# Four-state drives, DMA-built diagonals and one more GpSimd drive in a state-space layer

## The edit

B's diagonals are no longer masked by GpSimd after four broadcast loads: SyncE scatters four rows of B onto the diagonals of a zeroed DRAM area and loads that area as it is. From unit 1 on, passes 0 and 1, and passes 8 and 9, are driven by one GpSimd instruction of 2048 elements, whose B comes interleaved by four states (a DMA writes it so in DRAM before chunk 0 is loaded). GpSimd also takes the drive of pass 13 from VectorE, the first drives of the next unit stand at pass 13 in GpSimd's list (14 before), and two steps of ScalarE move by one pass.

```diff
--- before.py
+++ after.py
@@ -702,7 +702,7 @@
                                  scale=0.5).then_inc(self.tanh_ready, 1)
 
 
-def later_layers(nc, layer, x_res, consts, ffn_w, weights, b_dram, out_dram):
+def later_layers(nc, layer, x_res, consts, ffn_w, weights, b_dram, quad_dram, diag_dram, out_dram):
 
 
 
@@ -720,11 +720,13 @@
     NQ = len(LIFTED)
     QUAD_OF = {k + i: q for q, k in enumerate(LIFTED) for i in range(2)}
     GROUPS = sorted({k % NJ // 2 for k in LIFTED})
-    NG = len(GROUPS)
+    assert GROUPS == [0]
+    MIXED = (0, 8)
+    MIXED_CHUNKS = tuple(k // 2 for k in MIXED if k < NJ)
     READS = tuple(k for k in range(NI) if k not in QUAD_OF)
     NPR = len(READS)
-    POOL_DRIVES = (0, 1, 4, 5, 8, 9, 12)
-    POOL_PLAN = {0: (4,), 1: (5,), 6: (8, 9), 8: (12,), 14: (NI, NI + 1)}
+    POOL_DRIVES = (0, 1, 4, 5, 8, 9, 12, 13)
+    POOL_PLAN = {0: (4,), 1: (5,), 6: (8, 9), 8: (12,), 9: (13,), 13: (NI, NI + 1)}
     DVE_DRIVES = tuple(k for k in range(NI) if k not in POOL_DRIVES)
     NPD, NVD = len(POOL_DRIVES), len(DVE_DRIVES)
     FIRST_HALF = sum(k < NJ for k in DVE_DRIVES)
@@ -748,13 +750,12 @@
         d_diag = m.sb("d_diag", [P, DI, P])
         a_exp = m.sb("a_exp", [P, DI, NS])
         a_neg = m.sb("a_neg", [P, DI, NS])
-        same_t = m.sb("same_t", [P, TB])
 
         xt = m.sb("xt", [P, SU, SEQ + TAPS - 1])
         dt_ln1p = m.sb("dt_ln1p", [P, DI, UC])
         b_t = m.sb("b_t", [NS, UC])
         b_all = m.sb("b_all", [P, 2, NS, UC])
-        b_diag = m.sb("b_diag", [P, 2, NG, UC])
+        b_diag = m.sb("b_diag", [P, 2, UC])
         xc = m.sb("xc", [P, 2, DI, UC])
         z_gate = m.sb("z_gate", [P, NZ, DI, UC])
         delta = m.sb("delta", [P, 2, DI, UC])
@@ -782,10 +783,11 @@
         decay_ready, pool_driven, dve_driven, scanned, read_out, summed = (
             m.sem(n) for n in ("decay_ready", "pool_driven", "dve_driven", "scanned", "read_out", "summed"))
 
-        lifted, lift_copied, multiplied, diag_loaded, diag_ready = (
-            m.sem(n) for n in ("lifted", "lift_copied", "multiplied", "diag_loaded", "diag_ready"))
+        lifted, lift_copied, multiplied, zeros_stored, diag_stored, diag_loaded = (
+            m.sem(n) for n in ("lifted", "lift_copied", "multiplied", "zeros_stored", "diag_stored", "diag_loaded"))
 
         b_t_ready, b_saved = m.sem("b_t_ready"), m.sem("b_saved")
+        quad_stored = {c: m.sem(f"quad_stored{c}") for c in MIXED_CHUNKS}
         b_chunk = [m.sem(f"b_chunk{c}") for c in range(CHUNKS)]
 
         (xt_ready, z0_ready, z1_ready, z0_copied, z1_copied, c0_ready, c1_ready, xc_ready, gate_ready,
@@ -823,33 +825,53 @@
                 return states[:, k % NSC]
             return quad(k).rearrange("p (t a g) -> p a g t", a=2, g=GS)[:, k % 2]
 
-        def blocks(ap):
-
-            return ap.rearrange("p (b t) -> p b t", t=TB)
-
         @block.sync
         def _(sp):
+            def load_chunk(u, c):
+
+                slot = b_all[:, u % 2, c * CN:(c + 1) * CN, :]
+                if u > 0 and c in MIXED_CHUNKS:
+                    sp.wait_ge(quad_stored[c], 16 * u)
+                    sp.dma_start(slot.rearrange("p r c -> p (r c)"),
+                                 quad_dram[u % 2, MIXED_CHUNKS.index(c)].partition_broadcast(P)).then_inc(
+                                     b_chunk[c], 16)
+                else:
+                    sp.dma_start(slot, b_dram[u % 2, c * CN:(c + 1) * CN, :].partition_broadcast(P)).then_inc(
+                        b_chunk[c], 16)
+
             def spread_b(u):
 
                 sp.wait_ge(b_t_ready, u + 1)
                 for c in range(CHUNKS):
                     after(sp, b_chunk[c], 16 * u)
-                after(sp, diag_loaded, 16 * QN * NG * u)
+                after(sp, diag_loaded, 16 * u)
                 sp.dma_start(b_dram[u % 2], b_t[:]).then_inc(b_saved, 16)
                 sp.wait_ge(b_saved, 16 * (u + 1))
+                if u > 0:
+                    for c in MIXED_CHUNKS:
+                        sp.dma_start(quad_dram[u % 2, MIXED_CHUNKS.index(c)].rearrange("(t r) -> r t", r=CN),
+                                     b_dram[u % 2, c * CN:(c + 1) * CN, :],
+                                     allow_slow_non_contiguous=True).then_inc(quad_stored[c], 16)
                 if u == 1:
                     sp.wait_ge(ffn1.x_ready, NU)
                 if u >= 2:
                     sp.wait_ge(read_out, reads_to(u - 2, NI - 1))
                     sp.wait_ge(multiplied, NQ * TU * (u - 1))
                 for c in range(CHUNKS):
-                    sp.dma_start(b_all[:, u % 2, c * CN:(c + 1) * CN, :],
-                                 b_dram[u % 2, c * CN:(c + 1) * CN, :].partition_broadcast(P)).then_inc(b_chunk[c], 16)
-                for i, g in enumerate(GROUPS):
-                    for r in range(QN):
-                        sp.dma_start(b_diag[r:P:QN, u % 2, i, :],
-                                     b_dram[u % 2, QN * g + r, :].partition_broadcast(TB)).then_inc(diag_loaded, 16)
-
+                    load_chunk(u, c)
+                diagonal = diag_dram[u % 2].rearrange("(l x) -> l x", l=TB)[:, 0:QN * UC]
+                sp.dma_start(diagonal.rearrange("l (r b t) -> l r b t", r=QN, t=TB)[:, :, :, 0],
+                             b_dram[u % 2, 0:QN, :].rearrange("r (b l) -> l r b", l=TB),
+                             allow_slow_non_contiguous=True).then_inc(diag_stored, 16)
+                sp.wait_ge(diag_stored, 16 * (u + 1))
+                sp.dma_start(b_diag[:, u % 2, :],
+                             diag_dram[u % 2, 0:P * UC].rearrange("(p c) -> p c", p=P)).then_inc(diag_loaded, 16)
+
+            sp.wait_ge(zeros_ready, 1)
+            for par in range(2):
+                sp.dma_start(diag_dram[par, 0:P * UC].rearrange("(p c) -> p c", p=P),
+                             b_diag[:, 0, :]).then_inc(zeros_stored, 16)
+            sp.wait_ge(zeros_stored, 32)
             for u in range(NU):
                 spread_b(u)
             for u in range(NU):
@@ -865,22 +887,21 @@
                 after(pool, dx_copied, DI * (u - 1))
                 nc.gpsimd.tensor_tensor(dx[:, u % 2], delta[:, u % 2], xc[:, u % 2], ALU.mult).then_inc(dx_ready, 1)
 
-            def mask_b(u):
-
-                pool.wait_ge(w_tap_ready, 1)
-                pool.wait_ge(diag_loaded, 16 * QN * NG * (u + 1))
-                for i in range(NG):
-                    nc.gpsimd.tensor_tensor(blocks(b_diag[:, u % 2, i, :]), blocks(b_diag[:, u % 2, i, :]),
-                                            same_t[:].unsqueeze(1).broadcast_to([P, UC // TB, TB]),
-                                            ALU.mult).then_inc(diag_ready, 1)
-
             def drive(u, k):
                 h, j = divmod(k, NJ)
+                c = GS * j // CN
                 pool.wait_ge(dx_ready, u + 1)
-                pool.wait_ge(b_chunk[GS * j // CN], 16 * (u + 1))
+                pool.wait_ge(b_chunk[c], 16 * (u + 1))
                 await_slot(pool, u, k)
-                nc.gpsimd.tensor_tensor(pair(k), dx[:, u % 2, h, :].unsqueeze(1).broadcast_to([P, GS, UC]),
-                                        b_all[:, u % 2, GS * j:GS * (j + 1), :], ALU.mult).then_inc(pool_driven, 1)
+                if k in MIXED and u > 0:
+                    rows = b_all[:, u % 2, c * CN:(c + 1) * CN, :].rearrange("p r c -> p (r c)")
+                    nc.gpsimd.tensor_tensor(quad(k).rearrange("p (t r) -> p t r", r=QN),
+                                            dx[:, u % 2, h, :].unsqueeze(2).broadcast_to([P, UC, QN]),
+                                            rows.rearrange("p (t r) -> p t r", r=QN),
+                                            ALU.mult).then_inc(pool_driven, 2)
+                elif k - 1 not in MIXED or u == 0:
+                    nc.gpsimd.tensor_tensor(pair(k), dx[:, u % 2, h, :].unsqueeze(1).broadcast_to([P, GS, UC]),
+                                            b_all[:, u % 2, GS * j:GS * (j + 1), :], ALU.mult).then_inc(pool_driven, 1)
 
             def read(u, k):
                 j = k % NJ
@@ -889,6 +910,7 @@
                                         b_all[:, u % 2, GS * j:GS * (j + 1), :], ALU.mult).then_inc(read_out, 1)
 
             ffn1.gpsimd_zero(pool)
+            nc.gpsimd.memset(b_diag[:, 0, :], 0.0)
             nc.gpsimd.memset(xt[:, :, 0:TAPS - 1], 0.0).then_inc(zeros_ready, 1)
             for i in ffn1.steps:
                 ffn1.gpsimd_step(pool, i)
@@ -906,8 +928,6 @@
                             drive(u, d)
                         elif u + 1 < NU:
                             drive(u + 1, d - NI)
-                    if k == 1:
-                        mask_b(u)
                     if k == 4 and u + 2 < NU:
                         front.gpsimd_rstd(pool, u + 2)
                     if k == 11 and u + 1 < NU:
@@ -964,8 +984,6 @@
                 if i == 9:
                     for h in range(DI):
```

(16 more changed lines are left out.)

## What the kernel has to compute

```python
x = x + attn_a(_layernorm(x))
x = x + ffn(_layernorm(x))
x = x + attn_b(_layernorm(x))        # the state-space layer
x = x + ffn(_layernorm(x))

# attn_b, for each sequence
xc, z  = split(x @ W_in);  xc = silu(conv(xc) + conv_b)
B_ssm  = (xc @ W_xproj)[..., 16:]
delta  = softplus(xc @ W_dt + b_dt)
deltaA = exp(delta[..., None] * -exp(A_log))
dx     = delta * xc
def step(s, t):
    s = dA_t * s + dx_t[:, :, None] * B_t[:, None, :]
    y = einsum('bdn,bn->bd', s, B_t) + Dp * x_t
out = (y * silu(z)) @ W_out
```

## Baseline

| | us |
|---|---|
| median of 3 runs | 1229.48 |
| lowest, highest | 1228.9, 1232.27 |
| the profiled execution, its own time | 1228.36 |
| its span in the trace | 1226.7 |
| GpSimd (POOL) busy | 1101.9 (90%) |
| VectorE (DVE) busy | 1124.8 (92%) |
| TensorE (PE) busy | 1023.7 (83%) |
| ScalarE (ACT) busy | 870.4 (71%) |

### One profiled run, no edit

How to read it: one execution, slowest core, us unless ns; L and a number is a source line. 1 busy time by engine, 2 the same in 40 slices (tenths; PEclk the granted TensorE clock), 3 DMA queues, 4 the chain that set the end, 5 groups by cost and what they waited for, 6 DMA issues and landing times.

```text
span 1226.7 us, 19899 instructions
## 1 busy us (share of the span) xinstructions
PE 1023.7 (83%) x6336; PEld 721.3 (59%) x6336; DVE 1124.8 (92%) x1644; ACT 870.4 (71%) x1571; POOL 1101.9 (90%) x803
## 2 busy tenths in 40 slices
PE   5999999958977987888878879888788887885798
PEld 3666666746644555565655646556556565563576
DVE  4999999978759999999999999999999999999978
ACT  3444444438668788788788887888878878875685
POOL 5888888859658999999999999999999999999886
PEclk9999999979999999999899999998999999988899
DMA  5000000000033123032130330312303213030012
GB/s 191 1 1 0 0 0 0 1 0 2 1 147 147 42 106 147 1 148 98 51 147 2 147 146 2 148 50 99 147 1 148 98 51 147 2 147 1 1 44 95
DMA packets 17911, 82.99 MB, mean 68 GB/s; under 512 B 3872, under 2 KB 4640, under 8 KB 9504
## 3 DMA queue, kind: packets, MB, share of 16 engines
q1 hardware_dynamic: 17824, 81.90, 16.9%
HBM read 77.17 MB, written 4.72 MB: 67 GB/s over the span
## 4 chain that ended last, share of the span: by engine, by line
POOL 38%; issue 13%; PE 11%; DVE 9%; ACT 7%; POOLq 0%; DVEq 0%; ACTq 0%
POOL mamba_states L888 19%; POOL mamba_states L882 13%; DVE mamba_states L944 5%; PE mamba_ps L1009 4%; ACT mamba_ps L1319 2%; POOL mamba_dx L866 2%; PE mamba_ps L1006 1%; PE mamba_ps L672 1%; POOL mamba_b_diag L873 1%; PE mamba_ps L667 1%; PE mamba_ps L656 1%; DVE mamba_states L932 1%; DVE ffn_stats L618 1%; POOL mamba_rstd L146 1%; DVE mamba_ps L611 1%
## 5 line engine op out<-in xcount | busy, mean ns | idle before, releaser
L944 DVE TENSOR_TENSOR_SCAN mamba_states<-mamba_ps,mamba_states 128x512 f32<-128x512 f32 x512 | 587.3, 1204 | 24.3 <-ACT mamba_ps L1319 21.5
L888 POOL TENSOR_TENSOR mamba_states<-mamba_states,mamba_b_all 128x1024 f32<-128x1024 f32 x192 | 451.4, 2370 | 13.1 <-DVE mamba_states L944 13.1
L1319 ACT ACTIVATE mamba_ps<-mamba_delta,mamba_a_neg 128x510 f32<-128x510 f32 x512 | 345.3, 687 | 96.9 <-DVE mamba_states L944 96.7
L882 POOL TENSOR_TENSOR mamba_states<-mamba_dx,mamba_b_all 128x1024 f32<-128x1024 f32 x112 | 264.5, 2383 | 0.1
L1009 PE MATMUL mamba_ps<-ident,mamba_states 128*128 128x128 f32 x1536 | 222.6, 294 | 19.1 <-POOL mamba_states L888 19.0
L1009 PEld LDWEIGHTS mamba_ps<-ident,mamba_states 128*128 128x128 f32 x1536 | 186.7, 151 | 80.7 <-issue 46.2
L932 DVE TENSOR_TENSOR mamba_states<-mamba_ps,mamba_b_all 128x1024 f32<-128x1024 f32 x144 | 173.2, 1203 | 5.8 <-issue 5.8
L394 PE MATMUL att_ps_sum<-att_kv,att_triangle 128*128 128x288 f32 x512 | 142.0, 410 | 18.8 <-POOL att_kv L264 18.0
L264 POOL TENSOR_TENSOR att_kv<-att_qk,att_v_one 128x1152 f32<-128x1152 f32 x64 | 137.7, 2172 | 8.9 <-DVE att_qk L307 7.6
L1006 PE MATMUL mamba_ps<-mamba_xt,conv_w 128*128 128x512 f32 x256 | 119.9, 601 | 5.8 <-ACT mamba_z_gate L1240 5.8
L394 PEld LDWEIGHTS att_ps_sum<-att_kv,att_triangle 128*128 128x128 f32 x512 | 91.1, 190 | 50.2 <-POOL att_kv L264 21.6
(11 more groups left out here) (135 smaller groups left out, 1763.5 us busy)
## 6 DMA issues: line engine op xcount, KB each, us to landing
mamba_b_all<-b_rows SPq DMA_DIRECT2D x64, 1024.0 KB, 8.1
mamba_b_diag<-b_rows SPq DMA_DIRECT2D x64, 64.0 KB, 9.8
out_x<-x_res SPq DMA_DIRECT2D x16, 256.0 KB, 2.0
x_res<-in_x SPq DMA_DIRECT2D x1, 3584.0 KB, 13.6
x_res<-in_x SPq DMA_DIRECT2D x1, 512.0 KB, 3.9
conv_w<-in_conv_w SPq DMA_DIRECT2D x1, 512.0 KB, 4.5
b_rows<-mamba_b_t SPq DMA_DIRECT2D x16, 32.0 KB, 1.6
w_in<-in_W_in SPq DMA_DIRECT2D x1, 256.0 KB, 9.9
```

The source lines that it names most:

```text
L882: nc.gpsimd.tensor_tensor(pair(k), dx[:, u % 2, h, :].unsqueeze(1).broadcast_to([P, GS, UC]), b_all[:, u % 2, GS * j:GS * (j + 1), :], ALU ...
L888: nc.gpsimd.tensor_tensor(states[:, k % NSC], states[:, k % NSC], b_all[:, u % 2, GS * j:GS * (j + 1), :], ALU.mult).then_inc(read_out, 1)
L944: nc.vector.tensor_tensor_scan(flat, decay[:, n % ND].rearrange("p s t -> p (s t)"), flat, 0.0, ALU.mult, ALU.add).then_inc(scanned, 1)
L1319: nc.scalar.activation(decay[:, n % ND, :, 1:SEQ], seqs(delta[:, u % 2, h, :])[:, :, 1:SEQ], ACT.Exp, scale=a_neg[:, h, GS * j + g:GS * j ...
```

## Forecast, written ahead of the run

The prediction took GpSimd to bound the state loop: -1.2 + 2.35 - 2.0 = -0.9 us per unit, -13 us over 15 units, giving 1217 us, range 1207 to 1239.

## Timing with the edit

New time over old: 0.9913, so faster.

| | before | after |
|---|---|---|
| median, us | 1230.03 (5 runs) | 1218.36 (5 runs) |
| lowest, highest, us | 1228.9, 1232.27 | 1214.85, 1226.57 |
| the profiled execution, its own time | 1228.36 | 1226.57 |
| its span | 1226.7 | 1224.8 |

The change makes the kernel faster by 0.9%: the ratio is 0.9913, interval 0.9895 to 0.9931. The runs of after scatter over 12 us, those of before over 3 (over 6 in the twenty runs of it that the experiments are compared with), and the profiled execution of after is its slowest.

The account below looks back on a forecast made before the run.

Parts of the forecast that it names:

- GpSimd bounds the state loop: State loop, 400 to 1100 us: GpSimd, busy 690 of 700 us against VectorE's 678, was taken to set the time.
- VectorE loses a drive and isn't the new bound: VectorE's list in each unit: one drive fewer, -1.2 us, so VectorE would not become the bound.
- The masking goes, -1.23 us a unit: GpSimd's list: the masking of B's diagonals disappears, -1.28 us per unit, or -1.23 with the overlap of neighbours.
- The drive of pass 13 comes to GpSimd, +2.35 us: GpSimd's list: it takes over drive 13, adding 2.38 us per unit, or 2.35.
- A four-state drive takes 3.7 us, 2.0 us a unit saved: GpSimd: 2048 elements at 1.72 ns over a 0.185 us base take 3.7 us instead of 4.7, two drives per unit.
- -0.9 us a unit: GpSimd's net change per unit: -1.2 for masking, +2.35 for drive 13, -2.0 for the four-state drives.
- "Some ten microseconds of room" for the single-element DMAs: New DMAs before and after the chunks: some ten microseconds before the next unit's first drive, so little loss expected.
- The first drives at pass 13 can meet the last transposition, "a few tenths": GpSimd at pass 13: the earlier drive can meet the last transposition of the old states, perhaps a few tenths us.
- The sum: Whole kernel: -0.9 us per unit over 15 units gives -13 us, little of it lost, so 1217 us.
- The way to the other side: no faster rate, 1243 us: GpSimd: four-state drive stays at 4.7 us, sum +1.0 us per unit, 1243 us; chance of slower overall 0.18.

## Looking back

### Why the prediction was right

The cause of the gain: before, VectorE was full and GpSimd had some 0.2 to 0.4 us of room in a unit, and the change shortens both lists. VectorE gives the drive of pass 13 away, 1.1 us a unit (from its start to the next instruction). GpSimd takes it for 2.35 us and loses 1.3 us of masking and 1.7 us by the four-state drives, 0.6 us less in all. The unit, from one first drive to the next, went from 49.8 to 48.9 us. No part of it does it alone: with the drive of pass 13 back on VectorE the kernel took 1229.8 us, with the four-state drives undone 1234.5, with the masking back 1232.4, against 1230.0 before and 1218.4 with the whole change.

- **"GpSimd bounds the state loop."** Wrong of the kernel before, right of the kernel after. GpSimd was nearly full, but VectorE was the one that set the 49.8 us: with the drive of pass 13 back on VectorE and the rest of the change kept, GpSimd was busy 652 of 700 us instead of 690 and the period did not move. The prediction compared busy times, 690 against 678 us, and left out the 19.5 us (mostly 1.3 us in a unit) that VectorE waits for decays from ScalarE. Busy and waiting together it stood at 697.8 of 700 us.
- **VectorE loses a drive and isn't the new bound.** Right, but only by some 0.2 us a unit: without the waits for the DMA, VectorE waited 2.7 us in 700 for GpSimd's drives. With the masking back on GpSimd these waits were 18.6 us.
- **The masking goes, -1.23 us a unit.** Right: bringing it back made the unit 50.2 us instead of 48.9.
- **The drive of pass 13 comes to GpSimd, +2.35 us.** Right in size: the pair drive took 2364 ns.
- **A four-state drive takes 3.7 us, 2.0 us a unit saved.** The mechanism was right and the size a little off: it took 3.86 us, and undoing both made the unit 50.6 us, so they save 1.7 us. An operand that repeats in the innermost dimension did run faster on GpSimd: (3861 - 185) / 2048 = 1.79 ns an element against 2.13. The base of 185 ns is an estimate from the instructions of 144, 512 and 1024 elements. It isn't the order of the output: in the trace of before two pair drives that write the interleaved buffer took 4.74 us and two that write rows 4.67.
- **-0.9 us a unit.** Measured -0.87 (49.79 to 48.92), but by luck: two errors cancel. GpSimd's own sum is -1.23 + 2.35 - 1.7 = -0.6 us; the other 0.3 us are about the 0.2 to 0.4 us that GpSimd used to wait for VectorE's scan in most units, and which went when VectorE's list got shorter.
- **"Some ten microseconds of room" for the single-element DMAs.** This step failed. It was set without any row that priced such a DMA. The room was larger, 19 us: with chunk 0 copied in contiguous rows it landed at 628.8 us for a drive at 648.2. But interleaving 2048 elements one by one takes 18 to 23 us, where the contiguous copy takes 2, before chunk 0 may be loaded, so chunk 0 lands within a microsecond or so of the next unit's first drive, or after it. In the profiled execution GpSimd stood still for 11.0 us in all, before eight first drives. With the contiguous copy (the values then are the wrong ones) there was no such wait and the kernel took 1214.0 us, with times from 1212.9 to 1215.5. So the waits behind the interleaving cost 4.3 us at the median, and the scatter of the change's times from 1214.9 to 1226.6 goes with them.
- **The first drives at pass 13 can meet the last transposition, "a few tenths".** With the change GpSimd had no such wait. It shows only where GpSimd has room: with the drive of pass 13 back on VectorE it waited 0.4 us in most units (5.3 us in 700) for TensorE's transposition, and it cost nothing there.
- **The sum.** 1217 us was forecast as 13 us (15 x 0.9) off 1229.5, with the waits taken for little. Without them the kernel does reach 1214.0 us; with them the median is 1218.4. The forecast lies between the two, and that it came within 1.4 us of the median is in part luck: it left out the waits, and it took 0.9 us a unit where, without them, fourteen units went from 698.3 to 684.4 us, 1.0 each (0.9 in the middle ones, more in the first and the last).
- **The way to the other side: no faster rate, 1243 us.** Its sum is off: -1.2 + 2.35 is +1.15 us a unit and not +1.0, and 15 of these give 1247 us. With the drives of these passes by pairs again the unit was 50.6 us, only 0.8 more than before, as GpSimd first used up its room, and the kernel took 1234.5 us.

The Trainium skill (GPSIMD Engine Reference, Elementwise — side-by-side cycle accounting) gives 4497 ns for a two-input add of 2048 fp32 elements and calls its rate of about 2.6 cycles an element the floor of two inputs on the read port. The pair drives here come near it: two of 1024 elements took 4.73 us. The four-state drive, two inputs as well, took 3.86 us; the measurement decides, and the figure doesn't hold for this drive, one of whose inputs repeats in the innermost dimension.

What stays open: the move of ScalarE's two steps by one pass was not undone by itself, nor was the earlier place of the next unit's first drives, and VectorE's drive was never taken away without giving it to GpSimd. Nor do the runs show why the same interleaving takes 18 us in one unit and 23 in another.

### What to carry to other kernels

Count an engine as full by its busy time together with the waits that its own chain gives it: here VectorE at 678 of 700 us, with 19.5 us of waiting for decays, was the full one, GpSimd at 690 had a little room, and work had to leave both lists to gain more than that room. When one engine gets room, hand it work of the other; room alone was worth nothing here (1229.8 us against 1230.0). Before a DMA of single elements is put in front of a load, take its price from a trace and hold it against the time until the first consumer.

### What the runs showed of the hardware that was not expected

- A DRAM-to-DRAM copy of 2048 separate 4-byte elements (8 KB) took 18 to 23 us; the same 8 KB in contiguous rows about 2 us. The scatter of 2048 elements onto the diagonals, in the wake of the chunk loads, took 12 to 14.5 us.
- On GpSimd an instruction of 2048 elements with one operand repeated four times in the innermost dimension took 3861 ns, where two of 1024 elements that repeat it in an outer dimension took 4728 (2 x 2364).
